# A masked graph attention kernel: the order of the mask's transposition and the subtraction on VectorE

### Which function is being tuned?

```python
def _L0_gnn_ref(h, adj, a):              # N, D = 8192, 256
    d = h.shape[1]
    h1 = h @ a[:d]
    h2 = h @ a[d:]
    e = jax.nn.leaky_relu(h1 + h2.T, negative_slope=0.01)
    attention = jnp.where(adj > 0, e, NEG_BIG)
    attention = jax.nn.softmax(attention, axis=1)
    return attention @ h

h = jnp.maximum(_layernorm(x, axis=-1), 0.0)
x = x + _L0_gnn_ref(h, adj, L0_gnn_a)
```

### Which lines change?

Outside the head, the subtraction of the pair two back is placed ahead of the mask's transposition in VectorE's steps with an even `k`; the weights stay behind both.

```diff
                     else:
+                        if not (isinstance(V.v, int) and V.v == 1 and first and k < 2):
+                            subtract(g - 2, (k + 2) % 4, True, V.deep and not (enter and k < 2))
                         if V.dt and k % 2 == 0:
                             transpose_mask(V, n, kc)
-                        if not (isinstance(V.v, int) and V.v == 1 and first and k < 2):
-                            subtract(g - 2, (k + 2) % 4, True, V.deep and not (enter and k < 2))
                         if first:
                             side_work(V, k)
```

### What did one profiled run look like?

The page is one execution under the profiler, slowest core; times in us unless marked ns, Lnnn a source line. Parts: engine busy times, 40 slices in busy tenths (PEclk is TensorE's granted clock), DMA queues, the critical chain, the costliest instruction groups (busy, mean ns, idle before and its releaser), DMA issues.

```text
span 1551.3 us, 39208 instructions
## 1 busy us (share of the span) xinstructions
PE 1521.7 (98%) x12678; PEld 1511.9 (97%) x12678; DVE 1495.6 (96%) x2172; ACT 1163.1 (75%) x1180; POOL 446.4 (29%) x547
## 2 busy tenths in 40 slices
PE   5999999999999999999999999999999999999999
PEld 4999999999999999999999999999999999999998
DVE  7999999999999999999999999999999999999998
ACT  7887877778777777677777776777777777777774
POOL 6354234325452340111311411411401401401401
PEclk9999999999999999999999999999999999999999
DMA  6667767777777799999999999999999999999994
GB/s 218 218 200 230 215 211 228 233 251 226 239 225 250 220 227 234 224 200 200 226 202 204 227 192 208 225 200 205 227 199 204 225 198 206 216 192 205 229 199 98
DMA packets 436489, 330.99 MB, mean 213 GB/s; under 512 B 16705, under 2 KB 378177, under 8 KB 436417
## 3 DMA queue, kind: packets, MB, share of 16 engines
q1 hardware_dynamic: 411360, 288.94, 83.0%
q10 hardware_dynamic: 25056, 41.13, 8.4%
HBM read 308.90 MB, written 21.10 MB: 213 GB/s over the span
## 4 chain that ended last, share of the span: by engine, by line
PE 83%; DMA 5%; DVE 3%; issue 2%; ACT 2%; SPq 1%; ACTq 0%; DVEq 0%
PE acc L945 27%; PE acc L948 27%; PE acc L947 27%; DMA adj_in<-in_adj_dram 5%; PE T L912 2%; ACT mask L541 1%; DVE w_lo L792 1%; SPq L267 1%; DVE halves L781 1%; ACT w_hi L551 1%; DVE T L762 0%; DVE w_lo L796 0%; ACT w_hi L554 0%; DVE adj_in L896 0%; DVE adj_in L891 0%
## 5 line engine op out<-in xcount | busy, mean ns | idle before, releaser
L945 PE MATMUL acc<-h_hi,w_hi 128*128 128x258 f32 (+1 forms) x4096 | 1167.2, 285 | 10.3 <-DVE w_lo L792 7.0
L948 PE MATMUL acc<-h_hi,w_lo 128*128 128x258 f32 (+1 forms) x4096 | 1153.3, 282 | 0.0
L947 PE MATMUL acc<-h_lo,w_hi 128*128 128x256 f32 (+1 forms) x4096 | 1149.9, 281 | 0.0
L945 PEld LDWEIGHTS acc<-h_hi,w_hi 128*128 128x128 f32 x4096 | 772.0, 188 | 17.8 <-issue 7.4
L947 PEld LDWEIGHTS acc<-h_lo,w_hi 128*128 128x128 f32 x4096 | 778.3, 190 | 0.0
L948 PEld LDWEIGHTS acc<-h_hi,w_lo 128*128 128x128 f32 x4096 | 775.4, 189 | 0.0
L781 DVE SCALAR_TENSOR_TENSOR halves<-r_rep,g_all,T 128x512 f32<-128x512 f32 (+1 forms) x1024 | 712.0, 734 | 9.3 <-DVE w_lo L796 0.9
L541 ACT ACTIVATE mask<-adj_in,mhalf 128x2048 fp8e5<-128x2048 int32 x256 | 510.2, 1993 | 56.7 <-DMA adj_in<-in_adj_dram 55.9
L551 ACT ACTIVATE w_hi<-halves 128x1024 fp32r<-128x1024 f32 x336 | 353.8, 1057 | 192.2 <-DVE halves L781 183.8
L792 DVE SCALAR_TENSOR_TENSOR w_lo<-halves,w_hi 128x1024 fp32r<-128x1024 f32 x336 | 421.9, 1256 | 9.0 <-PE acc L948 4.9
L554 ACT ACTIVATE w_hi<-halves 128x1024 fp32r<-128x1024 f32 x176 | 185.2, 1057 | 97.2 <-DVE halves L781 93.8
(11 more groups left out here) (70 smaller groups left out, 339.3 us busy)
## 6 DMA issues: line engine op xcount, KB each, us to landing
adj_in<-in_adj_dram SPq DMA_DIRECT2D x672, 256.0 KB, 4.9
adj_in<-in_adj_dram SPq DMA_DIRECT2D x88, 1024.0 KB, 6.4
part_sums<-stage ACTq DMA_DIRECT2D x24, 516.0 KB, 6.7
xo<-part_sums ACTq DMA_DIRECT2D x24, 516.0 KB, 4.5
r_rep<-r_rows SPq DMA_DIRECT2D x39, 256.0 KB, 4.4
xb<-in_x_dram ACTq DMA_DIRECT2D x15, 512.0 KB, 7.0
out_dram<-xb ACTq DMA_DIRECT2D x15, 512.0 KB, 5.1
xb<-in_x_dram SPq DMA_DIRECT2D x14, 512.0 KB, 6.6
```

What stands on the lines that cost most here:

```text
L945: nc.tensor.matmul(acc[:, t, 0:WC], w_hi[:, k % HL, cols], rhs_hi, start=start and u == 0, stop=False)
L947: nc.tensor.matmul(acc[:, t, 0:D], w_hi[:, k % HL, cols], rhs_lo, start=False, stop=False)
L948: last = nc.tensor.matmul(acc[:, t, 0:WC], w_lo[:, k % LL, cols], rhs_hi, start=False, stop=stop and u == 1)
```

### How fast was the old version?

| | us |
|---|---|
| median of three runs | 1550.54 |
| the profiled execution, its own time | 1553.15 |
| its span in the profile | 1551.3 |
| TensorE matmul busy | 1521.7 |
| VectorE busy | 1495.6 |
| ScalarE busy | 1163.1 |
| VectorE's transpositions, 168 | 120.5 |
| VectorE's deep subtractions, 336 | 421.9 |

### What was predicted before the run?

TensorE was taken as the bound by a little, about 5.76 against VectorE's 5.51 us a step. Gains of 2 to 4 us and losses of 2 to 3 us nearly cancel: 0 to 2 us slower, 1551.5 us, range 1545 to 1558.5.

### Faster or slower?

The kernel now needs 1.0% more time.

| | before | after |
|---|---|---|
| median, us | 1551.38 (4 runs, 1549.37 to 1553.96) | 1567.99 (4 runs, 1567.12 to 1569.42) |
| ratio | | 1.0101, 95% interval 1.0085 to 1.0118 |
| span of the profiled execution, us | 1551.3 | 1565.3 |
| its first to its last transposition on VectorE, us | 966.5 | 978.8 |

The changed kernel is 16.6 us, about 1%, slower. No work was added: every instruction of VectorE is there as often as before. Of the 14.0 us between the two profiled spans, 12.3 lie between the first and the last of the 168 transpositions.

A forecast was written before the change was run, and what follows sets the result against it.

The forecast's parts named there:

- nothing is removed or added: VectorE's two-pair step from 630 us on: same work in the new order, 5.51 us, with 0.63 us for the transposition.
- the slack: VectorE's spare time in a step of two pairs beside TensorE: 5.51 against about 5.76 us, some 0.25 us.
- the earlier low part: Even pair's low part ready 0.63 us earlier, helping where TensorE starves for it: 2 to 4 us back together.
- late masks: Where ScalarE converts late, VectorE idles about 0.9 us before the subtraction, then transposes: 2 to 3 us lost in all.
- The strongest rival: VectorE's idling before subtractions in 35 late steps reaches TensorE, about 0.3 us each: 10 us, 1561 us; over 0.3% slower: 0.26.

### Why was the prediction wrong?

The prediction gave 1551.5 us, 1545 to 1558.5, and held "within 0.3%" for likeliest; measured were 1567.99 us, ratio 1.0101 (1.0085 to 1.0118).

**The main cause.** VectorE's products read the transposed mask. Before, a subtraction of 1.13 us stood between the transposition and the products, and by then the transposition had long been reported as done. The change puts the products directly behind it, so VectorE has to wait for its own last write: from the start of the transposition to the start of the next instruction 0.815 us on average instead of 0.645, 28.5 us over 168 chunks. It is shown by two runs. With the changed order kept but the products reading the other buffer of the transposed mask, the kernel took 1554.24 us (1.0005 of before, 0.9988 to 1.0023). With the old order kept but the subtraction made to wait for the transposition, it took 1591.08 us (1.0246, 1.0208 to 1.0283). A third run parts the cost in two: with the changed order and its wait kept, but the first product behind the transposition reading a fixed column, so that no register operation for an address stood between the wait and the products, it took 1561.20 us (1.0039, 1.0024 to 1.0055).

**The step that failed: "nothing is removed or added".** The prediction took 0.63 us for the transposition in both orders, as if it were a property of the instruction. It is a property of the pair: the 0.71 us instruction overlaps with its successor by 0.08 us only if the successor doesn't wait for it. That the products wait for a semaphore that the transposition raises stood in the code of before; the prediction left it out. The new wait was an addition, though no instruction was.

**A second term was off: the slack.** The prediction set VectorE's step of 5.51 us against 5.76 for TensorE, 48 multiplications at 0.12 us, and so gave VectorE 0.25 us of slack in a step. VectorE's step is right where nothing disturbs it (5.50 measured). TensorE's multiplications start 0.118 us apart, 5.66 us for 48, and 80 steps in loops took 455.4 us before, 5.69 each. So the slack was 0.16 to 0.19 us. This matters for the size: in a loop the wait and the register operation add 0.25 us or more, VectorE's step becomes 5.78 us, and VectorE is the bound there. The 80 steps in loops took 464.3 us after, 8.9 us more, and 455.2 with the fixed column, where only 0.12 us were added to a step, less than the slack. The 87 steps outside the loops took 3.3 us more after; since they took 3.8 us more with the dependence gone as well, what makes that difference is open, and so is the 0.4% that the kernel with the fixed column still lost.

**Where the rest of the 28.5 us went.** The stretch with the transpositions grew by only 12.3 us. VectorE stood idle for 10.9 us in it before, in front of transpositions (6.1 us) and deep subtractions (4.8 us), and for 3.6 us in front of the subtractions after, apart from the new wait; that makes 7.3 us. Of the 8.9 us left, 7.7 are in deep subtractions that ran long: over 1.3 us instead of 1.21, up to 1.8. Before, 31 of them took 15.0 us more than they would at 1.21, after 24 took 7.3 us more. All 55 lie beside work of GpSimd, of the short ones only 114 of 610. That GpSimd's work lengthens them is argued from this and not tested, and why fewer meet it after is open. The 16.6 us of the medians are 2.6 us more than the profiled spans differ by.

**The effects that the prediction did price are small, as it said.** It gave 2 to 4 us for the earlier low part and 2 to 3 us against it for late masks, and called them nearly equal. With the order changed and the dependence gone, the ratio was 1.0005 (0.9988 to 1.0023): together they are below what was resolved. Which of them is how large stays open.

**The strongest rival was the wrong one.** In it, idle time before the subtraction when masks are late reached TensorE, with 1561 us. In the kernel after, the deep subtraction waited for its high part only 3 times, for 3.6 us in all. That 1561 us lies nearer to the 1567.99 measured than the forecast does is luck: its mechanism isn't what made the time.

**A slip besides.** It said that VectorE transposes whole masks from 630 us on; the first of the 168 transpositions is at 566.3 us.

**What a wait on the instruction in front costs.** "Perfetto Trace Analysis" in the Trainium skill, section "DVE / Act Engine Instruction", says that the reported end of a VectorE instruction is when its writes are acknowledged and its semaphore is updated, and that the next may prefetch before that. The trace agrees: 0.63 us to a successor that doesn't wait, for a 0.71 us transposition, and 0.75 to one that does. "VectorE: DVE Perf Modes" in the Trainium skill, section "The DRAIN you can't avoid", says of a chain of copies that a semaphore after each "costs nothing extra here". It says this of copies that start only when the pipe in front is empty, semaphore or not. Here the successor without a wait starts 0.08 us before the transposition's end, and a wait on the instruction directly in front cost 0.12 us, 0.25 us and more in the loops; the sentence doesn't carry over, and the measurement decides.

### What carries over to other kernels?

Before moving an instruction, look at what its new neighbours signal and wait for. Here an instruction of the same engine between writer and reader hid the writer's end for nothing, and taking it out cost time though the work was the same. The wait cost more in loops, where an address was worked out behind it. VectorE's step was 3% shorter than TensorE's, and 0.25 us added to it changed which of them was the bound. To see this, compare counts of instructions in a window, since busy time hides it. A distance of 0.118 us rounded to 0.12 and added up 48 times made the slack look like 0.25 us instead of 0.16 to 0.19.

### What did the runs show of the hardware?

- Behind a 128x512 transposition of 0.71 us, VectorE's next instruction starts at 0.63 us without a wait on it, at 0.75 us with one, at 0.88 us with one and a register operation for an address behind it, and at 0.91 to 0.96 us with one and two operations of the sequencer for further waits behind it.
- A register operation that the trace times at 75 ns cost 0.13 us from start to start once it stood behind a wait that was really waited for (0.88 against 0.75 us where it didn't stand there).
- The trace names only part of the waits for an instruction directly in front: 80 of 168 carry a releaser in the kernel after (13.1 us). The 88 shorter ones start 0.03 to 0.04 us after the end of the transposition and are not listed as idle for it. The start-to-start distances show them all.
- A deep subtraction of 128x1024 took 1.21 us, and up to 1.8 us beside work of GpSimd: in the kernel before, all 31 that ran over 1.3 us lie beside it.
